# Router logits from the residual rows, with a router matrix less its column means and one choice for all node tiles

**Trace summary.** How to read it: one execution, slowest core, us unless ns; L and a number is a source line. 1 busy time by engine, 2 the same in 40 slices (tenths; PEclk the granted TensorE clock), 3 DMA queues, 4 the chain that set the end, 5 groups by cost and what they waited for, 6 DMA issues and landing times. The chain is left out here.

```text
span 1074.2 us, 21276 instructions
## 1 busy us (share of the span) xinstructions
PE 841.3 (78%) x5567; PEld 567.8 (53%) x5567; DVE 694.3 (65%) x1842; ACT 406.3 (38%) x1099; POOL 529.5 (49%) x555
## 2 busy tenths in 40 slices
PE   5999986767666676666666674927999997999994
PEld 2444434544344443443443343916878785877882
DVE  4886836776666666667766557684666664666662
ACT  4444431121122112212210001645767674776762
POOL 2200007777777777777777772002444443444442
PEclk9999998985777666777778767557999998999997
DMA  7754454455554545555453335602223331323331
GB/s 224 271 188 177 184 183 134 147 143 148 151 155 143 156 146 152 145 154 152 148 147 107 104 108 173 202 10 67 49 50 49 50 52 32 53 48 51 49 51 20
DMA packets 71835, 128.15 MB, mean 119 GB/s; under 512 B 14262, under 2 KB 46798, under 8 KB 71598
## 3 DMA queue, kind: packets, MB, share of 16 engines
q0 software_dynamic: 29520, 66.19, 25.4%
q1 hardware_dynamic: 27534, 42.96, 11.4%
q10 hardware_dynamic: 14672, 17.63, 5.3%
HBM read 86.80 MB, written 39.94 MB: 118 GB/s over the span
## 5 line engine op out<-in xcount | busy, mean ns | idle before, releaser
L784 POOL DMA_INDIRECT gathered<-y_table,row_idx x391 | 371.0, 949 | 247.5 <-POOLq L232 128.6
L839 PE MATMUL p_sum<-gathered,hot_w 128*128 x830 | 322.7, 536 | 152.1 <-SPq L775 143.7
L839 PEld LDWEIGHTS p_sum<-gathered,hot_w 128*128 128x128 f32 x830 | 195.9, 260 | 274.5 <-issue 246.5
L863 DVE TENSOR_TENSOR acc<-p_sum,acc 128x256 f32 x415 | 176.0, 424 | 166.2 <-PE p_sum L839 159.5
L1355 PE MATMUL p_h<-xe_h,w1h 128*128 128x128 f16 x896 | 175.9, 221 | 9.9 <-issue 6.8
L1355 PE MATMUL p_h<-xe_l,w1h 128*128 128x128 f16 x896 | 175.9, 221 | 0.0
L1355 PE MATMUL p_h<-xe_h,w1l 128*128 128x128 f16 x896 | 175.9, 221 | 0.0
L1366 PE MATMUL p_y<-w,h_h 128*128 x448 | 172.2, 385 | 2.7 <-DVE h_l L1430 2.7
L1264 POOL DMA_INDIRECT rows<-xn_table,read_now x56 | 55.1, 984 | 231.3 <-DMA out<-y,add_now 112.2
L1316 ACT ACTIVATE h<-p_h,params 128x128 f32<-128x128 f32 x448 | 128.2, 369 | 97.8 <-PE p_h L1355 97.8
L849 DVE TENSOR_SCALAR hot_w<-iota_row,dst_rel,weight 128x128 f32<-128x128 f32 x415 | 151.5, 366 | 2.8 <-PEq L232 2.8
(11 more groups left out here) (236 smaller groups left out, 938.0 us busy)
## 6 DMA issues: line engine op xcount, KB each, us to landing
y_table<-ystage SPq DMA_DIRECT2D x48, 512.0 KB, 2.6
x_first<-in_L_ffn_W ACTq DMA_DIRECT2D x64, 256.0 KB, 3.0
gathered<-y_table,row_idx POOLq DMA_INDIRECT x391, 2.8
out<-acc SPq DMA_DIRECT2D x5, 640.0 KB
xn_table<-xn SPq DMA_DIRECT2D x5, 640.0 KB, 3.6
wg<-in_L_gnn_W SPq DMA_DIRECT2D x8, 256.0 KB, 6.4
x_in<-in_x SPq DMA_DIRECT2D x3, 640.0 KB, 4.7
w1h<-in_x SPq DMA_DIRECT2D x1, 1280.0 KB
```

The lines of the kernel that those rows point to most:

```text
L784: pool.indirect_dma_start(out=gathered[:, (t + 1) % RING, :], out_offset=None, in_=y_table[:, :], in_offset=bass.IndirectOffsetOnAxis(ap=r ...
L839: pe.matmul(p_sum[p % SUMS][:, 0:D], hot_w[:, p % HOTS, :], gathered[:, ds(need[p % UNROLL] % RING, 1), :].rearrange("p a d -> p (a d)"), ...
L863: V.tensor_tensor(here, p_sum[p % SUMS][:, 0:D], here, ALU.add).then_inc(added, 1)
```

**Timings so far.**

- median of 3 runs: 1077.19 us (1077.15 to 1078.45)
- the profiled execution, its own time: 1075.94 us
- span of its records: 1074.2 us
- TensorE (PE) busy over the span: 841.3 us, 78%
- VectorE (DVE) busy: 694.3 us, 65%
- ScalarE (ACT) busy: 406.3 us, 38%
- GpSimd (POOL) busy: 529.5 us, 49%
- mean granted TensorE clock: 0.837 of full speed

**Computes.**

```python
x = x + relu(gnn(layernorm(x)))              # x: 3125 x 256; 50000 edges, 8 types
xt = layernorm(x)                            # what the expert layer gets
logits = xt @ Wr + br                        # Wr: 256 x 8
top_p, top_idx = top_k(softmax(logits), 2)
weights = top_p / top_p.sum(axis=-1, keepdims=True)
xn = (xt - mean(xt)) * rsqrt(var(xt) + eps)  # a second layernorm of xt
y[e] = gelu((xn * ln_g[e] + ln_b[e]) @ W1[e] + b1[e]) @ W2[e] + b2[e]
out = x + (weights of the two chosen experts * their y).sum()
```

**Patch.** TensorE turns the residual rows in `acc` as soon as VectorE has made them. The mean of a row times the column sums of the router matrix is what the normalisation takes off; so the column sums are made once (a matmul with ones), and `center_router` takes a 256th of them off the matrix. The logits of all 25 tiles go to one PSUM bank, and are scaled once by the first layernorm's inverse root (`stretch` is gone) and given the bias. The choice is one pass over all 25 tiles. ScalarE copies the turned tiles of a group and, in between, normalises the rows of the group before; the last group's are normalised after all copies. Five small preparations of VectorE go to GpSimd.

```diff
--- before.py
+++ after.py
@@ -900,10 +900,10 @@
 
             x_in = arr("x_in", [2, TG, D])
             xn = arr("xn", [2, TG, D])
-            xn_t = arr("xn_t", [4, D])
+            x1_t, wr_c = arr("x1_t", [4, D]), arr("wr_c", [KC, NX])
             stats, mv = arr("stats4", [TG, 6]), arr("mv4", [2, TG, 2])
-            var_eps, std, rstd = (arr(n, [2, 2, TG]) for n in ("var_eps4", "std4", "rstd4"))
-            shift, stretch = arr("shift", [2, TG]), arr("stretch", [NT])
+            var_eps, std = (arr(n, [2, 2, TG]) for n in ("var_eps4", "std4"))
+            shift, rstd = arr("shift", [2, TG]), arr("rstd4", [2, NT])
             iota_e, iota_slot, trash = arr("iota_e", [NX]), arr("iota_slot", [ST]), arr("trash", [1])
             later_h, ones_h = arr("later_h", [P], F16), arr("ones_h", [P], F16)
             not_first = arr("not_first", [NX, NT])
@@ -932,7 +932,8 @@
             unused = arr("unused", [ST])
 
             p_turn = [ps(f"p_turn4{k}", s4) for k in range(2)]
-            p_logit = [ps(f"p_logit{k}", s4) for k in range(2)]
+            p_logit, p_colsum = ps("p_logit", s4), ps("p_colsum", s4)
+            colsum_made, wr_ready = sem("colsum_made"), sem("wr_ready")
             p_later, p_tot, p_slot = ps("p_later", s4), ps("p_tot", s4), ps("p_slot", s4)
             x1_ready, x1_stored = sem("x1_ready"), sem("x1_stored")
             xn_ready, xn_stored = sem("xn_ready"), [sem("xn_stored0"), sem("xn_stored1")]
@@ -942,8 +943,6 @@
             gate_ready, gate_stored = sem("gate_ready"), sem("gate_stored")
             chosen_ready, ranks_ready = sem("chosen_ready"), sem("ranks_ready")
             tile_hots, row_hots, token_hots, hots_used = sem("tile_hots"), sem("row_hots"), sem("token_hots"), sem("hots_used")
-            EARLY_T = (NG - 1) * TG
-
             with nc.Block() as block:
                 @block.sync
                 def _(sp):
@@ -986,34 +985,41 @@
                     pool.memset(ones_h[:], 1.0).then_inc(iotas_ready, 1)
                     pool.affine_select(out=later_h[:], in_=ones[:], compare_op=ALU.is_ge, fill=0.0,
                                        base=0, pattern=[[-1, P]], channel_multiplier=1).then_inc(iotas_ready, 1)
+                    pool.tensor_scalar(valid[:], iota_col[:], float(N), None, ALU.is_lt).then_inc(iotas_ready, 1)
+                    pool.tensor_scalar(far[:], iota_col[:], float(N), FAR, ALU.is_ge, ALU.mult).then_inc(iotas_ready, 1)
+                    pool.tensor_scalar(tok_c[:], iota_col[:], 1.0 - HALF_N, None, ALU.add).then_inc(iotas_ready, 1)
+                    pool.memset(not_first[:, :, 1:NT], 1.0).then_inc(iotas_ready, 1)
+                    pool.memset(not_first[:, :, 0:1], 0.0).then_inc(iotas_ready, 1)
 
                 @block.scalar
                 def _(act):
                     def normalize(g, t):
-                        nc.scalar.activation(xn[:, g % 2, t, :], acc[:, g * TG + t, :], ACT.Identity,
-                                             bias=shift[:, g % 2, t:t + 1], scale=rstd[:, g % 2, 1, t:t + 1]).then_inc(xn_ready, 1)
+                        n = g * TG + t
+                        if t == 0:
+                            act.wait_ge(shift_ready, g + 1)
+                            wait_from_first(act, xn_stored[g % 2], 16 * (g // 2))
+                        nc.scalar.activation(xn[:, g % 2, t, :], acc[:, n, :], ACT.Identity,
+                                             bias=shift[:, g % 2, t:t + 1], scale=rstd[:, 1, n:n + 1]).then_inc(xn_ready, 1)
 
                     def keep(g, t):
                         n = g * TG + t
                         act.wait_ge(turned, n + 1)
                         wait_from_first(act, tile_logit, n - 3)
-                        nc.scalar.activation(xn_t[:, n % 4, :], p_turn[n % 2][:, 0:D], ACT.Copy).then_inc(kept, 1)
+                        nc.scalar.activation(x1_t[:, n % 4, :], p_turn[n % 2][:, 0:D], ACT.Copy).then_inc(kept, 1)
 
                     def root(g):
                         act.wait_ge(var_ready, g + 1)
                         nc.scalar.activation(std[:, g % 2, :, :], var_eps[:, g % 2, :, :], ACT.Sqrt).then_inc(root_ready, 1)
 
-                    root(0)
                     for g in range(NG):
-                        act.wait_ge(shift_ready, g + 1)
-                        wait_from_first(act, xn_stored[g % 2], 16 * (g // 2))
-                        normalize(g, 0)
-                        for t in range(1, TG):
-                            normalize(g, t)
-                            keep(g, t - 1)
-                            if t == TG - 2 and g + 1 < NG:
-                                root(g + 1)
-                        keep(g, TG - 1)
+                        for t in range(TG):
+                            keep(g, t)
+                            if g > 0:
+                                normalize(g - 1, t)
+                            if t == TG - 2:
+                                root(g)
+                    for t in range(TG):
+                        normalize(NG - 1, t)
                     act.wait_ge(gap_ready, 1)
                     nc.scalar.activation(ratio[:], gap[:], ACT.Exp).then_inc(ratio_ready, 1)
                     for u in range(2 * NG):
@@ -1028,23 +1034,26 @@
                 @block.tensor
                 def _(pe):
                     def turn(n):
-                        pe.wait_ge(xn_ready, n + 1)
+                        pe.wait_ge(x1_ready, n // TG + 1)
                         wait_from_first(pe, kept, n - 1)
                         for c in range(KC):
-                            mm = pe.transpose(p_turn[n % 2][:, c * P:(c + 1) * P],
-                                              xn[:, n // TG % 2, n % TG, c * P:(c + 1) * P], ident[:])
+                            mm = pe.transpose(p_turn[n % 2][:, c * P:(c + 1) * P], acc[:, n, c * P:(c + 1) * P], ident[:])
                         mm.then_inc(turned, 1)
 
                     pe.wait_ge(rows_loaded, 32)
+                    for c in range(KC):
+                        mm = pe.matmul(p_colsum[:, 0:NX], ones[:], wr[:, c, :], start=(c == 0), stop=(c == KC - 1))
+                    mm.then_inc(colsum_made, 1)
                     turn(0)
                     for n in range(NT):
                         if n + 1 < NT:
                             turn(n + 1)
+                        if n == 0:
+                            pe.wait_ge(wr_ready, 1)
                         pe.wait_ge(kept, n + 1)
-                        bank, at = divmod(n, EARLY_T)
                         for c in range(KC):
-                            mm = pe.matmul(p_logit[bank][:, at * NX:(at + 1) * NX], xn_t[:, n % 4, c * P:(c + 1) * P],
-                                           wr[:, c, :], start=(c == 0), stop=(c == KC - 1))
+                            mm = pe.matmul(p_logit[:, n * NX:(n + 1) * NX], x1_t[:, n % 4, c * P:(c + 1) * P],
+                                           wr_c[:, c, :], start=(c == 0), stop=(c == KC - 1))
                         mm.then_inc(tile_logit, 1)
 
                     pe.wait_ge(iotas_ready, 5)
@@ -1090,29 +1099,31 @@
 
                     def roots(g):
                         h = g % 2
+                        now = rstd[:, :, g * TG:(g + 1) * TG]
                         dve.wait_ge(root_ready, g + 1)
                         if g > 1:
                             dve.wait_ge(xn_ready, TG * (g - 1))
-                        link(dve, V.reciprocal(rstd[:, h, :, :], std[:, h, :, :]))
-                        link(dve, V.tensor_tensor(rstd[:, h, :, :], rstd[:, h, :, :], var_eps[:, h, :, :], ALU.mult))
-                        link(dve, V.tensor_tensor(std[:, h, :, :], std[:, h, :, :], rstd[:, h, :, :], ALU.add))
+                        link(dve, V.reciprocal(now, std[:, h, :, :]))
+                        link(dve, V.tensor_tensor(now, now, var_eps[:, h, :, :], ALU.mult))
+                        link(dve, V.tensor_tensor(std[:, h, :, :], std[:, h, :, :], now, ALU.add))
                         link(dve, V.tensor_scalar(std[:, h, :, :], std[:, h, :, :], 0.5, None, ALU.mult))
-                        link(dve, V.reciprocal(rstd[:, h, :, :], std[:, h, :, :]))
-                        V.scalar_tensor_tensor(shift[:, h, :], mv[:, h, :, 0], -1.0, rstd[:, h, 1, :], ALU.mult, ALU.mult
+                        link(dve, V.reciprocal(now, std[:, h, :, :]))
+                        V.scalar_tensor_tensor(shift[:, h, :], mv[:, h, :, 0], -1.0, now[:, 1, :], ALU.mult, ALU.mult
                                                ).then_inc(shift_ready, 1)
-                        link(dve, V.tensor_tensor(stretch[:, g * TG:(g + 1) * TG], std[:, h, 1, :], rstd[:, h, 0, :], ALU.mult))
-
-                    def logits_of(bank, first, end):
-                        n = end - first
-                        dve.wait_ge(tile_logit, end)
-                        at = logits[:, first:end, :]
```

(35 more changed lines are left out.)

**Effect.** The kernel needs nearly the same time, 0.32% less.

The changed kernel takes 1072.97 us (median of 8, 1070.77 to 1077.28) against 1076.52 us for the kernel before (median of 8, 1075.31 to 1078.45). The ratio is 0.9968, with a 95% interval of 0.9954 to 0.9981: faster by 3.5 us by the medians. The time lies within the predicted range, 2.2 us above the predicted value.

The account below looks back on a forecast made before the run. TensorE was taken to carry the stage until VectorE's choice ends it; 6.9 us (start) plus 1.7 (borders) minus 2.6 (choice) gave net 6.0 us saved, so 1070.8 us, range 1067.5 to 1073.5.

Parts of the forecast that it names:

- The start: Start of the stage's TensorE rows: turning begins near 658.6 us instead of 665.5, needing only the residual; 6.9 us saved.
- The group borders: Four group borders on TensorE: waits for ScalarE's next normalised row, 0.31 us shown, vanish; about 1.7 us saved.
- The extra microsecond: TensorE's first tiles: if the clock stays high after idling 3 us instead of 10, another 1 us may come.
- The single choice: VectorE's choice after the last logit: one pass over all tiles takes 6.7 us instead of 4.1; 2.6 us lost.
- The rival: ScalarE waits for stores, stopping TensorE's copies: three waits of 3 us would give 1080 us; slower overall 0.03.
- The step that failed: Before the first residual: five small operations go to GpSimd, so VectorE's residual begins at about 657.0 us; no cost counted.
- the sum: Stage between gathers and experts: 6.9 and 1.7 us saved, 2.6 us lost, net 6.0 us.

**Why the prediction was right on the stage and short on the whole.**

The changed stage, counted from the last sum of the gather stage ahead of it to the first read of the expert stage behind it, fell from 68.1 to 61.7 us. The main cause of that gain is ScalarE's new order on TensorE's new source. TensorE turns residual rows, and ScalarE's copies of them no longer stand behind its normalising, so TensorE starts its rows 6.9 us sooner within the stage. The main cause of the whole kernel's gain being 3.5 us and not 6 is outside the stage: with three scalar operations that the change puts into GpSimd's program, each of the 391 gathers of the stage ahead took 957 ns in the mean instead of 949, and that stage 3.2 us more. The kernel before with these three operations alone moved to GpSimd was 0.28% slower, about 3 us.

- **The start: predicted 6.9 us, measured 6.9 us.** The forecast took the first turn to follow the first residual instead of the first normalised rows. From VectorE's first operation of the stage to the first turn it was 8.46 us before and 1.55 us after. It is the order on ScalarE that earns it: with TensorE on the residual rows but ScalarE normalising a group ahead of its copies as before, TensorE turned two tiles and waited 6.68 us for the first copy, and the stage took 68.5 us instead of 61.7.
- **The group borders: predicted 1.7 us, measured 2.0 us.** TensorE's stretch fell from 31.89 to 29.84 us; the four waits of 0.31 us for ScalarE's next normalised row are gone from the trace. Before, a turn at a border began 1.63 us after the last one and elsewhere 1.17 us, so the four borders cost 1.84 us. The extra microsecond that a high clock might have brought hardly showed: the granted clock was 0.87 of full speed from 660 to 664 us and 0.50 (1.2 GHz) from 664 us to the end of the loop, so only the first turns ran faster (0.66 us for four instead of 1.09).
- **The single choice: predicted 2.6 us lost, measured 2.6 us lost.** From the last logit to the last choice it took 6.74 us instead of 4.10. Only the reading of this term needs a supplement: with the choice in two passes again the stage took 64.3 us, 2.6 us more than with one. Counted from the last sum, TensorE ends 9.0 us sooner than before, but VectorE's last inverse roots only 1.1 us sooner. TensorE now ends at 692.24 us, just after them (691.88 us), and the early pass has nothing left to hide under.
- **The rival, a wait of ScalarE for the store of normalised rows that would also hold back TensorE's copies, did not come.** No idle time of ScalarE in the stage ended with a store, and TensorE ran without a gap from the first logits to the last.
- **The step that failed: the move of five small operations to GpSimd was counted as 0.9 us won and nothing paid, and the start of the stage was taken to stay at 657.0 us.** In the stage the saving is real: with the five back on VectorE it took 62.9 us instead of 61.7. But the stage began 3.9 us later, 3.2 us of it because the gather stage took 496.4 us instead of 493.3. GpSimd issues those gathers one after another and is their pace: 1.262 us apart in the mean instead of 1.254, 957 ns each instead of 949. Seven traces of six kernels with scalar operations on GpSimd show 955 to 958 ns in the mean and a shortest gather of 949 to 952 ns; four kernels without show 948 to 949 ns and 942 ns, also where the two memsets of the five stayed on GpSimd. Put alone into the kernel before, the three scalar operations made it slower by 0.28% (0.16 to 0.40%). The changed kernel with all five on VectorE, in a wait of the last group, is 0.52% faster than the kernel before (0.40 to 0.64%), 5.6 us, near the 6 us that the sum had promised.

So the time fell within the range by the width of the range. The value forecast lay 6.4 us below the runs that it started from, the kernel gained 3.5 us, and the loss in the gather stage was no term of the sum and no rival.

Seen by themselves the five preparations are thus a loss on GpSimd: they win 1.2 us in their own stage and pay 3.2 us in the stage before (2.3 us in a second pair of traces, of the changed kernel and the one with all five late on VectorE). In the kernel before they did not even win: with only their move to GpSimd that stage took 68.5 us instead of 68.1, as VectorE then waited 1.33 us for the second group's input, ahead of the first inverse roots.

What stays open is the mechanism. The scalar operations run at 662.6 us and later, and the last gather leaves GpSimd at 656.0 us, so they do not contend with the gathers; their presence in GpSimd's program is enough, and the two memsets did not do it. Whether it is their kind or that they are three was not separated. The Trainium skill fits with a gather being work of software: "DMA: Bandwidth & Descriptors", section "SWDGE vs HWDGE vs iDMA", says that for transfers issued from GpSimd one of its cores computes the descriptors in code; the traces agree in that every gather holds GpSimd for 0.94 us or more. The Trainium skill's "GPSIMD Engine Reference", section 2.1, adds that GpSimd looks each instruction's routine up in a table and calls it. Whether another placing of the code or of the instructions accounts for the longer gathers was not tried. Open is also why the kernel with only the memsets on GpSimd did not show its shorter gather stage in its whole time (1071.05 us, against 1071.44 us with only the scalar operations there, where the two traces differ by 3 us). For the memsets, then, the whole time does not confirm what the trace shows.

**What to carry to other kernels.**

A small operation moved to an idle engine is not free where that engine paces another stage: compare the mean of that engine's most frequent instruction before and after, also in stages that the change doesn't touch, since 8 ns times 391 took back half of what the changed stage won here. When rows must pass through an in-order engine twice, put first the pass that the bottleneck waits for: the copy for TensorE stood behind the normalising, and the kernel with the old order took 6.8 us longer in the stage. Hiding part of a choice under a stretch pays only while the stretch outlasts the inputs of that part; once TensorE ended only 0.4 us behind VectorE's last inverse roots, one wide pass (6.7 us behind the last logit) beat two (9.1 us).

**What the runs showed of the hardware.**

- With three scalar operations in GpSimd's program, carried out only after the gathers, an indirect gather took 955 to 958 ns in the mean instead of 948 or 949, and 949 or 952 ns at the shortest instead of 942. From start to start it was 1.260 to 1.263 us instead of 1.253 or 1.254. Seven traces have the longer values and four the shorter ones, and both kinds were seen on each of three chips.
- TensorE's records show it busy throughout from 664 to 692 us, with turns of 128 columns and products of 8 columns in 32-bit floats, and the granted clock stayed at 0.50 (1.2 GHz) all that time.
- GpSimd needed 0.30 to 0.35 us for a scalar operation over 128x25 elements, VectorE 0.12 to 0.28 us.
